# Inverse sums turned in 32x32 blocks, a root on GpSimd, idle products and new orders in an attention and feed-forward layer

## The chip, the cores and the metric

The kernel runs on one core of one Trainium2 chip. The metric is the device time of one execution in microseconds (us), the median of several runs. Engines are named as in the profile: PE (TensorE) multiplies matrices, DVE (VectorE), ACT (ScalarE) and POOL (GpSimd) work element by element, SP (SyncE) issues the DMAs. Each engine runs its own list of instructions in order; semaphores tie the lists together.

## The reference

The layer takes x of 4 batches x 256 tokens x 256 and adds to it an attention and a sparse feed-forward branch, both fed by the same layer norm:

```python
xn = _layernorm(x, axis=-1)
x = x + _L0_attn_ref(xn, w_aq, w_ak, w_av, w_ao) + _L0_ffn_ref(xn, w_gate, w_up, w_down)
```

Attention has 4 groups of 4 heads of width 128: queries, keys and values are projected, queries and keys rotated by position (cos, sin), scores masked causally, put through a softmax, applied to the values and projected back by `w_ao`. The feed-forward branch forms `silu(xn w_gate) * (xn w_up)` of width 1024, keeps of every 4 neighbours the two that are largest in magnitude and multiplies by `w_down`.

## The kernel before

Float32 accuracy is made of three faster products: each operand is split into a high part and a remainder (`_hi`, `_lo`), and `product` (L894) adds hi x hi, hi x lo and lo x hi. ACT casts the high parts (`split_hi`, `p_high`, `heads_high`, `keys_high`, `queries_high`), and a second engine subtracts to get the remainders: DVE for probabilities and values (`p_low`, `values_low`), POOL for keys, queries, heads and most weights (`keys_low`, `queries_low`, `heads_low`, `split_lo`). Weights arrive raw in tiles that later hold something else, are split once, and stay in SBUF.

A batch has 256 tokens, two tiles of 128. For each of 4 groups `g` the steps are: `queries` (PE) into two PSUM banks; `rotate` (DVE, three multiplications for each bank, L668 to L670) and `rotary_sums` (POOL, L349); `scores` (PE); `maxima` (DVE); `exponentials` (ACT), which also gives the row sums; `transpose_p` (PE) in three blocks, each followed by `p_high` and `p_low`; `weigh_values` (PE); `scale_heads` (DVE, L713), which multiplies by the inverse sums; `heads_high`, `heads_low`; `project_heads` (PE) into the bank `acc`. The feed-forward half of width 512 (`a` is 0 or 1) runs between: `gate_and_up` (PE), `silu` (ACT), `hidden` (DVE), `magnitudes` (ACT), `compare_members` and `keep_two_of_four` (DVE, L735 to L745), then `project_down` (PE, L1038) into the same `acc`.

`scale_heads` needs the inverse of a row's sum along the free axis of every partition, while the sums lie one to a partition. `invert_sums` (L689) therefore writes 8 inverses for each of 128 tokens, SP stores them in DRAM (`spread_inverses`, L253) and loads them back, broadcast to all partitions. In `inv_row` the inverses of one head then stand 8 floats apart.

The norm's root is ACT's `sqrt` (L424) and DVE's reciprocal, refined by one Newton step (`inverse_roots`, L632): once for batch 0 at the start, once for the other three near the end of batch 0.

The order of work is written by hand, engine by engine: `first_batch` (with the loads and splits of the weights), `batch(it)` in a loop of three, and `after_batches`. The end of batch `it - 1` runs inside `batch(it)`: its group 3, its second `project_down` and so on. Two PSUM banks (`pj`) take all projections in turn; `bank_free` (L888) makes PE wait until the user two uses earlier has read its bank. The loads of SP stand in one queue (`LOADS`, `first_batch` L289), and one that has to wait for its place holds up all behind it.

Of the kernel before, what the change touches and what calls it, by code (L numbers as in the profile page):

```python
# [18 lines left out]
def layer_program(nc, x, w_aq, w_ak, w_av, w_ao, w_gate, w_up, w_down, cos, sin, identity, causal, out):  # L19
# [13 lines left out]
    ROPE = 2 + 2 * G  # L33

# [20 lines left out]
    with ExitStack() as ctx:  # L55
# [3 lines left out]
        def sem(name):  # L59
            return ctx.enter_context(nc.semaphore(name))  # L60
# [19 lines left out]
        std = sb("std", [P, B * TT])  # L80
# [13 lines left out]
        row_inv = sb("row_inv", [P, 2, TT * H])  # L94
        inv_row = sb("inv_row", [P, 2, P, TT * H])
# [54 lines left out]
        p_exp = sem("p_exp")  # L150
        inv_ready = sem("inv_ready")
# [20 lines left out]
        def wait_count(eng, signal, it, per, count):  # L172

            value = it * per + count
            if not isinstance(value, int) or value > 0:
# [9 lines left out]
                  inv_row[:, 0].rearrange("p q s -> p (q s)"), inv_row[:, 1].rearrange("p q s -> p (q s)"),  # L185
# [57 lines left out]
        inverse_rows = nc.dram_tensor("inverse_rows", (2, P, TT * H), F32, kind="Internal").ap()  # L243
# [8 lines left out]
        def _(sp):  # L252
            def spread_inverses(it, g):  # L253
# [35 lines left out]
            def first_batch():  # L289
# [883 lines left out]
```

## Time and profile before

| | us |
|---|---|
| median of 3 runs | 337.29 (336.16 to 337.74) |
| the profiled execution | 337.77 |
| its span, first to last instruction | 336.0 |
| PE busy | 303.6 (90%) |
| DVE busy | 274.5 (82%) |
| ACT busy | 187.3 (56%) |
| POOL busy | 152.7 (45%) |

The profile's span ends 1.8 us before the execution's own time. The first batch takes the first 78.66 us, each of the three loop batches about 76, the tail 29.6; a stage is taken to begin where PE begins the first scores of `scores(it - 1, 3)`. A busy time counts every moment at which an instruction of that engine is under way. The granted clock of PE has two levels: 1.00 is 2.4 GHz, 0.50 is 1.2 GHz.

### The profile page before, as it was taken

The page shows a single profiled execution, that of the slowest core. Times are in us where ns is not written, and L with a number is a line of the kernel's source. Part 1 is how long each engine was busy: PE and PEld are TensorE (multiplying, and loading weights), DVE is VectorE, ACT ScalarE, POOL GpSimd, SP SyncE. Part 2 cuts the span into 40 slices and gives each one's busy share as a digit, 9 for nine tenths or more (in the row PEclk, how much of TensorE's full clock was granted, in tenths as well). Part 3 has the DMA queues.
Part 4 walks back from the last instruction along what each step waited for, and adds up shares of the span by engine and source line. Part 5 has one row for each costly group of instructions (what it writes and reads, how often), then busy time and mean ns, then how long its engine had stood idle before and what let it go on. Part 6 is the DMA issues. An engine that isn't in the chain of part 4 may idle for free.

```text
span 336.0 us, 6088 instructions
## 1 busy us (share of the span) xinstructions
PE 303.6 (90%) x2132; PEld 278.1 (83%) x2132; DVE 274.5 (82%) x432; ACT 187.3 (56%) x455; POOL 152.7 (45%) x115
## 2 busy tenths in 40 slices
PE   1849999499989999989999999989999999989795
PEld 0749789499978998979988998979988998978784
DVE  4698887958999696987999696987999696987851
ACT  3838986547542566476552566476552566476521
POOL 0797797334375434334175434334174534334022
PEclk9978999789999999999999999999999999999999
DMA  7955132302000210013000210013000110023010
GB/s 234 357 142 189 64 126 73 117 2 62 2 0 3 63 66 0 2 63 94 0 0 0 62 63 0 0 63 94 0 0 0 62 63 0 0 63 94 2 63 31
DMA packets 17086, 19.52 MB, mean 58 GB/s; under 512 B 2992, under 2 KB 13744, under 8 KB 17072
## 3 DMA queue, kind: packets, MB, share of 16 engines
q1 hardware_dynamic: 17072, 19.34, 18.4%
q8 instruction: 8, 0.13, 0.2%
q14 instruction: 6, 0.05, 0.1%
HBM read 18.22 MB, written 1.11 MB: 58 GB/s over the span
## 4 chain that ended last, share of the span: by engine, by line
PE 32%; issue 27%; POOL 20%; DVE 16%; ACT 2%; DMA 2%; POOLq 0%; SPq 0%; DVEq 0%; ACTq 0%
PE banks L896 8%; PE banks L898 7%; PE banks L897 7%; POOL ot_lo L366 5%; POOL qt L349 5%; PE banks L1038 4%; POOL kt L349 3%; POOL kt_lo L355 3%; DVE heads_t L713 2%; POOL q L360 2%; DVE rot L669 2%; PE banks L1001 2%; DMA ident<-in_identity_dram 2%; DVE rot L668 1%; DVE qt L670 1%
## 5 line engine op out<-in xcount | busy, mean ns | idle before, releaser
L349 POOL TENSOR_TENSOR qt<-qt,rot 128x512 f32<-128x512 f32 x32 | 41.5, 1297 | 67.0 <-DVE qt L670 66.8
L366 POOL TENSOR_TENSOR ot_lo<-heads_t,ot_hi 128x512 fp32r<-128x512 f32 x32 | 41.6, 1312 | 60.4 <-ACT ot_hi L473 60.4
L466 ACT CAST pt_hi<-banks 128x512 fp32r<-128x512 f32 x48 | 28.1, 589 | 31.8 <-PE banks L1001 31.3
L713 DVE TENSOR_TENSOR heads_t<-banks,inv_row 128x512 f32<-128x512 f32 x32 | 36.5, 1152 | 5.7 <-PE banks L898 5.7
L896 PE MATMUL banks<-wo_hi,ot_hi 128*128 128x256 f32 x128 | 37.4, 292 | 1.8 <-POOL ot_lo L366 1.8
L896 PE MATMUL banks<-xt_hi,wq_hi 128*128 128x256 f32 x128 | 37.5, 293 | 0.5 <-DVE kt L670 0.5
L720 DVE TENSOR_TENSOR hid<-banks,hid 128x256 f32<-128x256 f32 x32 | 13.6, 424 | 29.5 <-ACT hid L480 29.4
L445 ACT ACTIVATE p<-banks,neg_max 128x128 f32<-128x128 f32 x64 | 22.6, 367 | 25.8 <-DVE neg_max L682 25.7
L898 PE MATMUL banks<-wo_hi,ot_lo 128*128 128x256 f32 x128 | 36.0, 281 | 0.0
L897 PE MATMUL banks<-wo_lo,ot_hi 128*128 128x256 f32 x128 | 36.0, 281 | 0.0
L897 PE MATMUL banks<-xt_lo,wq_hi 128*128 128x256 f32 x128 | 36.0, 281 | 0.0
L898 PE MATMUL banks<-xt_hi,wq_lo 128*128 128x256 f32 x128 | 36.0, 281 | 0.0
L1001 PE MATMUL banks<-ident,p 128*128 128x128 f32 x192 | 28.6, 277 | 7.8 <-DVE pt_lo L698 7.7
L698 DVE TENSOR_TENSOR pt_lo<-banks,pt_hi 128x512 fp32r<-128x512 f32 x48 | 32.3, 681 | 2.7 <-ACT pt_hi L466 2.6
L460 ACT ACT_TABLE_LOAD x26 | 33.4, 1283 | 1.2 <-PEq L1164 0.7
L473 ACT CAST ot_hi<-heads_t 128x512 fp32r<-128x512 f32 x32 | 19.4, 619 | 23.5 <-DVE heads_t L713 23.5
L1038 PE MATMUL banks<-wd,hid 128*128 128x256 f32 x128 | 31.5, 397 | 0.0
L668 DVE TENSOR_TENSOR rot<-banks,sin_t 64x512 f32<-64x512 f32 x40 | 27.7, 693 | 4.5 <-PE banks L898 3.2
L455 ACT ACTIVATE p<-banks,neg_max 128x256 f32<-128x256 f32 x64 | 29.6, 489 | 2.4 <-PE banks L1001 1.5
L1001 PEld LDWEIGHTS banks<-ident,p 128*128 128x128 f32 x192 | 22.3, 142 | 10.0 <-DVE pt_lo L698 8.8
L669 DVE TENSOR_TENSOR rot<-banks,sin_t 64x512 f32<-64x512 f32 x40 | 27.3, 684 | 0.5
L1038 PEld LDWEIGHTS banks<-wd,hid 128*128 128x128 f32 x128 | 24.9, 201 | 3.3
(118 smaller groups left out, 951.6 us busy)
## 6 DMA issues: line engine op xcount, KB each, us to landing
inv_row<-inverse_rows SPq DMA_DIRECT2D x16, 512.0 KB, 3.7
x_sb<-in_L_attn_x_dram SPq DMA_DIRECT2D x4, 256.0 KB, 6.8
wd<-in_L_ffn_w_gate_dram SPq DMA_DIRECT2D x2, 512.0 KB, 6.1
inv_row<-in_L_attn_w_aq_dram SPq DMA_DIRECT2D x2, 512.0 KB, 6.5
wd<-in_L_ffn_w_down_dram SPq DMA_DIRECT2D x1, 1024.0 KB, 4.9
stage<-in_L_attn_w_ao_dram SPq DMA_DIRECT2D x2, 512.0 KB, 3.5
out_dram<-x_sb SPq DMA_DIRECT2D x4, 256.0 KB, 4.1
p<-in_L_attn_w_ak_dram SPq DMA_DIRECT2D x1, 512.0 KB, 3.9
```

The source lines that it names most:

```text
L349: pool.tensor_tensor(target, target, rot[:, i], ALU.add).then_inc(rope_done, 1)
L366: pool.tensor_tensor(ot_lo[:, t], heads_t[:, t], ot_hi[:, t].bitcast(F32), ALU.subtract).then_inc(o_ready, 1)
L460: act.preload_act_table_set(name)
L668: dve.tensor_tensor(rot[0:HALF, i], src[HALF:D], over_heads(sin_t[HALF:D], 2), ALU.mult)
L669: dve.tensor_tensor(rot[HALF:D, i], src[0:HALF], over_heads(sin_t[0:HALF], 2), ALU.mult)
L698: dve.tensor_tensor(pt_lo[:, j], tp[(5 * g + j) % 2].rearrange("p (h q) -> p h q", h=H), pt_hi[:, j].bitcast(F32), ALU.subtract).then_inc( ...
L713: dve.tensor_tensor(heads_t[:, t], tp[(5 * g + 3 + t) % 2].rearrange("p (h q) -> p h q", h=H), inv_row[:, g % 2].rearrange("p q (t h) -> p ...
L896: pe.matmul(out, left_hi, right_hi, start=start, stop=False, skip_group_check=shared)
L897: pe.matmul(out, left_hi, right_lo, start=False, stop=False, skip_group_check=shared)
L898: return pe.matmul(out, left_lo, right_hi, start=False, stop=stop, skip_group_check=shared)
L1001: last = pe.transpose(tp[(5 * g + j) % 2][:, h * P:(h + 1) * P], p[:, h], ident[:])
L1038: pe.matmul(acc[:, t * M:(t + 1) * M], hid[:, r, t * P:(t + 1) * P], wd[:, a, r], start=False, stop=False, skip_group_check=True)
```

## The change

1. **Inverse sums.** The 8 inverses of a token are written into a row of 32 (`row_inv`), DVE turns each 32x32 block (`row_inv_t`), SP stores 128 x 32 floats, and the load back takes 4 runs of 1 KB for each partition where it took one of 4 KB. In `inv_row` 32 neighbouring tokens of one head now stand side by side, and `scale_heads` reads runs of 32.
2. **The root.** POOL computes `var_eps ** -0.5` (`inverse_root`); ACT's `sqrt`, its two table loads and DVE's reciprocal go.
3. **Idle products.** PE multiplies a tile of zeros into `acc`: 18 products of 512 columns ahead of the first transposes, 4 between `queries(0, 0)` and `gate_and_up(0, 0)`. DVE fills the tile.
4. **Orders.** New orders of loads, splits and steps on all engines.

```diff
-    LOADS = [K_W, O0_W, Q0_W, GATE0_W, UP0_W, V_W, Q1_W, GATE1_W, Q2_W, UP1_W, Q3_W, O2_W, O1_W, O3_W]
+    LOADS = [K_W, O0_W, Q0_W, GATE0_W, Q1_W, UP0_W, V_W, UP1_W, GATE1_W, Q2_W, O2_W, Q3_W, O1_W, O3_W]
...
-                sp.dma_start(inverse_rows[g % 2], row_inv[:, g % 2]).then_inc(inv_stored, 16)
+                sp.dma_start(inverse_rows[g % 2], row_inv_t[:, g % 2]).then_inc(inv_stored, 16)
...
+                rows = inverse_rows[g % 2].rearrange("(k s) q -> k (s q)", s=BLOCK)[:, 0:TT * H * BLOCK]
+                sp.dma_start(inv_row[:, g % 2], rows.unsqueeze(0).broadcast_to([P, P // BLOCK, TT * H * BLOCK])
+                             ).then_inc(inv_loaded, 16)
...
                 load(Q0_W)
                 load(GATE0_W)
+                load_x(3)
+                load(Q1_W)
                 load(UP0_W)
                 load(V_W)
-                load_x(3)
-                load_x(2)
-                load(Q1_W)
+                load(UP1_W)
                 load_x(1)
                 load(GATE1_W)
+                load_x(2)
                 load(Q2_W)
...
+            def inverse_root(n):
+                pool.wait_ge(var_ready, n + 1)
+                pool.tensor_tensor(rstd0[:, tiles_of[n]], var_eps[:, tiles_of[n]], minus_half[:, tiles_of[n]], ALU.pow
+                                   ).then_inc(root_ready, 1)
...
@@ gpsimd, batch @@
                 rotary_sums(it, 0)
-                heads_low(it - 1, 2)
+                heads_low(it - 1, 2, (0,))
+                keys_low(it)
                 rotary_sums(it, 2)
+                heads_low(it - 1, 2, (1,))
                 queries_low(it, 0)
-                keys_low(it)
                 rotary_sums(it, 4)
...
+            def fill_warm():
+                dve.memset(warm[:], 0.0)
+                dve.memset(minus_half[:], -0.5)
+                dve.memset(row_inv[:], 1.0).then_inc(warm_ready, 1)
...
-                dve.reciprocal(row_inv[:, g % 2], row_sum[:, g % 2].rearrange("p t h -> p (t h)")).then_inc(inv_ready, 1)
+                dve.reciprocal(row_inv[:, g % 2, 0:TT * H], row_sum[:, g % 2].rearrange("p t h -> p (t h)")
+                               ).then_inc(row_inverted, 1)
+                dve.wait_ge(row_inverted, n + 1)
+                dve.transpose(row_inv_t[:, g % 2], row_inv[:, g % 2]).then_inc(inv_ready, 1)
...
-                    dve.tensor_tensor(heads_t[:, t], tp[(5 * g + 3 + t) % 2].rearrange("p (h q) -> p h q", h=H),
-                                      inv_row[:, g % 2].rearrange("p q (t h) -> p t h q", t=TT)[:, t], ALU.mult
+                    dve.tensor_tensor(heads_t[:, t].rearrange("p h (k q) -> p h k q", q=BLOCK),
+                                      tp[(5 * g + 3 + t) % 2].rearrange("p (h k q) -> p h k q", h=H, q=BLOCK),
+                                      inv_row[:, g % 2].rearrange("p k (t h q) -> p t h k q", t=TT, h=H)[:, t], ALU.mult
                                       ).then_inc(o_scaled, 1)
@@ vector, first_batch @@
                 compare_members(0, 0)
-                invert_sums(0, 1)
-                maxima(0, 2, (0,))
+                maxima(0, 2, (1,))
+                p_low(0, 1, (0,))
                 keep_two_of_four(0, 0)
-                p_low(0, 1, (0,))
-                maxima(0, 2, (1,))
                 p_low(0, 1, (1,))
...
+            def warm_up(products):
+                pe.wait_ge(warm_ready, 1)
+                for _ in range(products):
+                    pe.matmul(acc, warm[:, 0:P], warm[:], start=True, stop=True)
...
@@ tensor, first_batch @@
+                warm_up(18)
                 transpose_xn(0)
                 keys(0)
                 queries(0, 0)
+                warm_up(4)
                 gate_and_up(0, 0, (0, 1))
...
@@ tensor, batch @@
                 queries(it, 0)
-                transpose_p(it - 1, 3, (0,))
+                transpose_p(it - 1, 3, (0, 1))
                 project_heads(it - 1, 2, (0,))
-                transpose_p(it - 1, 3, (1,))
+                queries(it, 1)
+                transpose_p(it - 1, 3, (2,))
+                scores(it, 0, (0,))
+                weigh_values(it - 1, 3, (0,))
                 project_heads(it - 1, 2, (1,))
-                transpose_p(it - 1, 3, (2,))
-                weigh_values(it - 1, 3, (0,))
-                scores(it, 0, (0,))
-                queries(it, 1)
                 scores(it, 0, (1,))
+                weigh_values(it - 1, 3, (1,))
                 project_down(it - 1, 1)
-                weigh_values(it - 1, 3, (1,))
```

**POOL at the start of the program.** The lines that end in `_lo` are the remainders of weights (`wo`, `wq`, `wu`, `wg`), those on `kt` and `qt` the rotary sums. Before:

```order
L340 TENSOR_TENSOR wo_lo<-heads_t,wo_hi 128x1024
L343 TENSOR_TENSOR wq_lo<-hid,wq_hi 128x512 x2
L349 TENSOR_TENSOR kt<-kt,rot 128x512 x2
L343 TENSOR_TENSOR wu_lo<-wd,wu_hi 128x512 x2
L349 TENSOR_TENSOR qt<-qt,rot 128x512 x2
L343 TENSOR_TENSOR wq_lo<-inv_row,wq_hi 128x512 x4
L349 TENSOR_TENSOR qt<-qt,rot 128x512 x2
L343 TENSOR_TENSOR wg_lo<-wd,wg_hi 128x512 x2
```

With the change:

```order
L355 TENSOR_TENSOR rstd<-var_eps,minus_half 128x2
L347 TENSOR_TENSOR wo_lo<-heads_t,wo_hi 128x1024
L350 TENSOR_TENSOR wq_lo<-hid,wq_hi 128x512 x2
L361 TENSOR_TENSOR kt<-kt,rot 128x512 x2
L350 TENSOR_TENSOR wu_lo<-wd,wu_hi 128x512 x2
L350 TENSOR_TENSOR wq_lo<-inv_row,wq_hi 128x512 x2
L361 TENSOR_TENSOR qt<-qt,rot 128x512 x2
L355 TENSOR_TENSOR rstd<-var_eps,minus_half 128x6
L347 TENSOR_TENSOR wo_lo<-wd,wo_hi 128x1024
L350 TENSOR_TENSOR wg_lo<-wd,wg_hi 128x512 x2
```

The root stands ahead of all, and the remainder of the second queries' weights (`wq_lo<-inv_row`) has moved ahead of the rotary sums of the first queries (`qt<-qt,rot`).

**DVE in a loop batch, from the second remainder of the probabilities of group 3 (L698) on.** L735 to L745 are `keep_two_of_four`, L692 inverts sums, L682 is the maxima of the next group's first tile. Before:

```order
L698 TENSOR_TENSOR pt_lo<-banks,pt_hi 128x512
L735 TENSOR_TENSOR mag<-beats 128x512
L736 TENSOR_TENSOR mag<-beats 128x512
L738 TENSOR_TENSOR beats<-mag 128x256
L741 TENSOR_TENSOR mag<-mag,beats 128x2x256
L742 TENSOR_TENSOR mag<-mag,beats 128x512
L745 SCALAR_TENSOR_TENSOR hid<-mag,hid 128x256 x4
L697 REGISTER_ALU
L698 TENSOR_TENSOR pt_lo<-banks,pt_hi 128x512
L692 RECIPROCAL row_inv<-row_sum 128x8
L681 ISA
L682 TENSOR_REDUCE neg_max<-banks 128x4
```

With the change (L718 is the old L698, L756 to L766 the old L735 to L745, L699 the maxima):

```order
L718 TENSOR_TENSOR pt_lo<-banks,pt_hi 128x512
L717 REGISTER_ALU
L718 TENSOR_TENSOR pt_lo<-banks,pt_hi 128x512
L698 ISA
L699 TENSOR_REDUCE neg_max<-banks 128x4
L756 TENSOR_TENSOR mag<-beats 128x512
L757 TENSOR_TENSOR mag<-beats 128x512
L759 TENSOR_TENSOR beats<-mag 128x256
L762 TENSOR_TENSOR mag<-mag,beats 128x2x256
L763 TENSOR_TENSOR mag<-mag,beats 128x512
L766 SCALAR_TENSOR_TENSOR hid<-mag,hid 128x256 x4
L702 REGISTER_ALU
```

The third remainder and the first maxima have moved ahead of `keep_two_of_four`, and the inverse of the sums has left this place.

## Rows read from the trace of the kernel before

**Rows 1.** Stretches: width, busy PE PEld DVE ACT POOL, clock, DMA share, GB/s.
```profile
0.00:78.66 78.66, 60.74 (x371) 54.70 (x371) 60.43 (x106) 49.05 (x95) 47.99 (x36) 0.91 0.45 139
78.66:155.34 76.68, 73.65 (x538) 67.75 (x538) 66.32 (x103) 42.60 (x112) 34.08 (x26) 1.00 0.13 39
155.34:230.88 75.54, 73.29 (x537) 67.73 (x537) 65.16 (x99) 41.95 (x111) 31.57 (x25) 1.00 0.10 31
...
306.45:336.00 29.55, 22.56 (x154) 20.15 (x153) 17.44 (x26) 11.76 (x29) 7.39 (x6) 0.99 0.09 28
```

**Rows 2.** Waits of PE: who waited for whom, us in total, times, longest.
```profile
PE banks L1001 <- DVE pt_lo L698: 7.7, 5, 4.2
PE banks L907 <- DMA ident<-in_identity_dram: 7.4, 1, 7.4
PE banks L896 <- DVE qt L670: 4.8, 8, 0.9
PE banks L896 <- POOL wu_lo L343: 4.1, 1, 4.1
```

**Rows 3.** PE alone, same columns: keys(0), gate_and_up(0, 0), and keys, project_down of batch 2.
```profile
9.46:14.91 5.45, 5.45 (x24) 1.00 1.10 356
22.90:28.36 5.46, 5.46 (x25) 0.50 0.77 237
...
161.20:164.13 2.93, 2.93 (x28) 1.00 0.00 0
182.54:185.81 3.27, 3.27 (x18) 1.00 0.24 59
```

**Rows 4.** POOL, start of the program: start, us, line, tiles, [idle before].
```profile
12.33 2.54 POOL L343 TENSOR_TENSOR wq_lo<-hid,wq_hi 128x512 fp32r<-128x512 f32 x2
...
19.10 3.69 POOL L343 TENSOR_TENSOR wu_lo<-wd,wu_hi 128x512 fp32r<-128x512 f32 x2
...
25.94 2.98 POOL L343 TENSOR_TENSOR wq_lo<-inv_row,wq_hi 128x512 fp32r<-128x512 f32 x2
```

**Rows 5.** ACT, start of the program.
```profile
0.74 1.28 ACT L460 ACT_TABLE_LOAD   x1 [0.74 <-PEq L1164]
...
14.53 2.08 ACT L422 CAST wu_hi<-wd 128x1024 fp32r<-128x1024 f32 x1
```

**Rows 6.** DVE by line: count, busy us, mean ns, idle before.
```profile
L713 DVE TENSOR_TENSOR heads_t<-banks,inv_row 128x512 f32<-128x512 f32 x32 | 36.5, 1152 | 5.7 <-PE banks L898 5.7
...
L670 DVE TENSOR_TENSOR qt<-banks,cos_t 128x512 f32<-128x512 f32 x32 | 22.1, 692 | 0.4
...
L692 DVE RECIPROCAL row_inv<-row_sum 128x8 f32<-128x8 f32 x16 | 3.1, 191 | 0.0
```

**Rows 7.** DVE, both keep_two_of_four of the batch that begins at 155.34.
```profile
175.30 0.52 DVE L735 TENSOR_TENSOR mag<-beats 128x512 bf16<-128x512 bf16 x1
...
181.82 0.68 DVE L698 TENSOR_TENSOR pt_lo<-banks,pt_hi 128x512 fp32r<-128x512 f32 x1
...
211.61 0.41 DVE L735 TENSOR_TENSOR mag<-beats 128x512 bf16<-128x512 bf16 x1
...
217.04 0.68 DVE L698 TENSOR_TENSOR pt_lo<-banks,pt_hi 128x512 fp32r<-128x512 f32 x1
```

**Rows 8.** POOL under the first of them.
```profile
177.71 2.90 POOL L355 TENSOR_TENSOR kt_lo<-kt,kt_hi 128x512 fp32r<-128x512 f32 x2
```

**Rows 9.** DMA of 37 to 43, an inverse pair.
```profile
DMA packets 288, 0.53 MB, mean 88 GB/s; under 512 B 160, under 2 KB 160, under 8 KB 288
...
inv_row<-inverse_rows SPq DMA_DIRECT2D x1, 512.0 KB, 3.5
```

**Rows 10.** DMA of 51 to 56, one piece of weights.
```profile
DMA packets 528, 0.52 MB, mean 105 GB/s; under 512 B 16, under 2 KB 528, under 8 KB 528
...
stage<-in_L_attn_w_ao_dram SPq DMA_DIRECT2D x1, 512.0 KB, 3.4
```

**Rows 11.** PE in the tail.
```profile
312.75 0.66 PE L1001 MATMUL banks<-ident,p 128*128 128x128 f32 x4 [2.50 <-DVE pt_lo L698]
```

More of the change, by code:

```diff
@@ L813, in batch @@
                 scale_heads(it - 1, 2)
+                invert_sums(it - 1, 3)
                 rotate_queries(it, 0)
-                p_low(it - 1, 3, (0, 1))
+                p_low(it - 1, 3)
+                maxima(it, 0, (0,))
                 keep_two_of_four(it - 1, 1)
-                p_low(it - 1, 3, (2,))
-                invert_sums(it - 1, 3)
-                maxima(it, 0)
+                maxima(it, 0, (1,))
                 rotate_queries(it, 1)
-                scale_heads(it - 1, 3, (0,))
@@ L822, in batch @@
-                hidden(it, 0, (0,))
+                scale_heads(it - 1, 3)
                 invert_sums(it, 0)
-                scale_heads(it - 1, 3, (1,))
+                hidden(it, 0, (0, 1))
+                maxima(it, 1, (0,))
                 p_low(it, 0, (0,))
-                hidden(it, 0, (1,))
-                maxima(it, 1)
                 values_low(it)
-                p_low(it, 0, (1,))
+                maxima(it, 1, (1,))
                 rotate_queries(it, 2)
-                hidden(it, 0, (2, 3))
@@ L832, in batch @@
-                p_low(it, 0, (2,))
+                p_low(it, 0, (1, 2))
+                hidden(it, 0, (2,))
+                invert_sums(it, 1)
                 scale_heads(it, 0, (0,))
+                hidden(it, 0, (3,))
+                scale_heads(it, 0, (1,))
+                maxima(it, 2, (0,))
                 compare_members(it, 0)
+                p_low(it, 1, (0,))
                 add_residual(it - 1)
-                scale_heads(it, 0, (1,))
+                p_low(it, 1, (1,))
                 keep_two_of_four(it, 0)
-                p_low(it, 1, (0,))
@@ L850, in batch @@
                 scale_heads(it, 1, (1,))
+                hidden(it, 1, (3,))
             def after_batches():
+                maxima(B - 1, 3, (0,))
                 compare_members(B - 1, 1)
-                maxima(B - 1, 3)
                 p_low(B - 1, 2, (0, 1))
                 keep_two_of_four(B - 1, 1)
+                maxima(B - 1, 3, (1,))
+                p_low(B - 1, 2, (2,))
+                scale_heads(B - 1, 2, (0,))
                 invert_sums(B - 1, 3)
-                scale_heads(B - 1, 2, (0,))
@@ L859, in after_batches @@
-                p_low(B - 1, 2, (2,))
                 scale_heads(B - 1, 2, (1,))
@@ L1119, in after_batches @@
+                scores(B - 1, 3, (1,))
+                transpose_p(B - 1, 2, (2,))
                 weigh_values(B - 1, 2, (0,))
```

231 lines of the change are left out of this document (118 added, 113 removed).

## The prediction, made before the changed kernel ran

> **What bounds the kernel now.** I read the stretches first [rows 1]. PE is busy for 73.3 of the 75.5 us of a loop batch and DVE for 65.2, so in the loop PE is the bound and only 2.25 us a batch can be had from its waits. The first batch is another matter: PE is busy for 60.7 of 78.7 us, at a mean granted clock of 0.91. The tail has 7 us without PE. Then the waits of PE [rows 2]: 7.4 us for the identity at the start, 4.1 for POOL's remainder of the first up weights (`wu_lo`), 4.2 in one piece for a remainder of probabilities on DVE, and many short ones for a PSUM bank that DVE's rotation has not read yet (4.8 in 8 waits). Last the pace of PE [rows 3]: `keys(0)` makes 24 products in 5.45 us (0.227 each), the same step in batch 2 takes 2.93. The first `gate_and_up` took 5.46 at granted clock 0.50. For `keys(0)` the row says 1.00; I go by the pace, which is that of the 0.50 stretch.
>
> So the reader should see three stages: a start bound by weights and a slow clock, a loop bound by PE itself, and a tail that is a chain of handovers. The sum is made against the profiled execution (337.77); the median shown, 337.29, lies 0.48 below it.
>
> **The start.** The idle products can begin once DVE has filled the tile. ACT's first instruction stands at 0.74 [rows 5]; with a fill of about half a microsecond I put the first product at 1.3 (an estimate). At half pace 512 columns take 2 x 0.227 = 0.454, so 18 take 8.2 and end at 9.5. At full pace (2.93 / 24 = 0.122 for 256 columns) 18 take 4.4 and end at 5.7. In [rows 3] each slow stretch lasts some 5.5 us, so I let 12 run at half pace and 6 at full, which ends at 8.2. The transposes began at 7.4 when the identity had come [rows 2], so they slip by 0.8, with ends of 0 and 2.1. `keys(0)` then runs 2.5 us faster. But `queries(0, 0)` needs `wq_lo`, whose POOL work ended at 12.33 + 2.54 = 14.87 [rows 4], just where the slow keys ended (14.91). That chain starts behind the same transposes and gets no faster. **Price of the first idle products: between 0 and +2, and no gain by itself.**
>
> POOL's root is not in the trace. Its nearest neighbours are ACT's root with its table load of 1.28 [rows 5], which leave, and POOL's whole 128x512 operations of about 1.3 [rows 4]; 128x2 elements should take less. From 0.1 to 1.3 us it fits in the time until the transposes begin, so I take 0. The second root has a whole batch of cover.
>
> The first up weights now stand behind 768 KB more in SP's queue (`load_x(3)`, Q1). At 356 GB/s [rows 3] that is 2.2 us, so ACT's cast goes from 14.53 [rows 5] to 16.7 and ends at 18.8. POOL's remainder, 3.0 to 3.7 [rows 4], ends at 21.8 to 22.5 instead of 22.79: `gate_and_up(0, 0)` starts 0.3 to 1.0 earlier. If the clock stays up, its products save another 2.5. Most of that does not reach the next step: the rotary sums of the first queries now stand on POOL behind the remainder of Q1 (2.98 [rows 4]), so `scores(0, 0)` gets its last operand at about 22.2 + 2.7 + 2 x 1.3 = 27.5, against PE's 28.4. The same count for the next splits leaves under 1 us. I take -0.6 up to the third queries.
>
> From there `p_low(0, 1)` is ahead of `keep_two_of_four`, so PE's 4.2 us wait goes, and with it the slow clock behind it, some 2 us of the 0.91 in [rows 1]. Late next is `project_down(0, 0)`: its hidden values come when `keep_two_of_four` (5.4 [rows 7]) is done, and by my count PE is there 1.5 to 2 us earlier. Net -4. **First batch: -4.5.** Ends: -10.5 (all idle time but the 7.4 at the start) and +2 (the idle products' slip, nothing else won).
>
> **The loop.** `scale_heads` takes 1152 ns, reading one inverse in 8 floats. The same shape from PSUM with a dense table takes 692 (`qt`, L670) [rows 6]. With runs of 32 I take 0.69, so DVE loses 8 x 0.46 = 3.7 us a batch. Added are 4 turns of 128x32, which the trace does not show: between a reciprocal of 128x8 (0.19) and a 128x512 operation (0.69) [rows 6]. I take 0.2, as they are nearer in size to the former. Net -2.9 a batch on an engine that is not the bound.
>
> The load of inverses keeps its bytes but takes 1 KB runs. The nearest row is a piece of weights in such runs: 528 packets, 3.4 us to landing, against 3.5 for 288 packets [rows 9, 10]. I take 0. The Trainium skill (DMA: Bandwidth & Descriptors, Why small descriptors are slow) holds against this that each packet costs about 3 cycles of the bus beside its 32-byte beats; that would be 35 for 32, an estimate of 0.1 us here. The trace shows no such loss, and the load has several us of slack in either case.
>
> What the new order does is seen around `project_down(it - 1, 1)`, in us after the batch's first scores. Before, `keep_two_of_four` ran from 19.96 to 26.5 (175.30 to 181.82 less 155.34 [rows 7]) and PE came at 27.2 (182.54 [rows 3]): no wait. Now DVE has the third remainder ahead of it. This waits for ACT's cast of the third block, whose transposes stand on PE behind `queries(it, 1)` and end at about 21. So: cast 21.7, remainder 22.4, maxima 23.0, then 5.4 for `keep_two_of_four`: 28.4. PE, by adding its blocks, comes at 27.3 and waits 1.1. Maxima (1.2) and six rotations of about 0.7 follow, so the second bank is free at 33.8; PE's second `gate_and_up` asks at 33.2 and waits 0.6. Later `keep_two_of_four(it, 0)` ends at about 63.6 and PE asks at 62.9: 0.7. New waits are 2.4 in all against 2.25 removed, an even exchange. My count ignores overlaps like the 0.07 at 181.82, where the next operation begins before the one ahead has ended [rows 7], and they add up over some 40 DVE instructions. I take **-1.0 a batch, -3.0**, between 0 by the count and -2.25 by the floor. On the other side a batch could lose 1. The first loop batch is 1.1 longer than the second [rows 1]; I count half of that as won, **-0.5**.
>
> **The tail.** The new order puts `keep_two_of_four` ahead of the second maxima, and PE waits for it for about 3.1 where it waited 2.5 [rows 11]. The last `scale_heads` is 0.5 shorter and lies on the path. **0**, ends -1.5 and +1.
>
> Sum: -4.5 - 3.0 - 0.5 = -8.0, so 329.8 for the profiled execution, **329.3 as a median**.
>
> **The rivals.**
> - *All waits go.* PE's work hardly changes, so the floor is what counts: -8 in the first batch, -2.25 x 3 - 1 in the loop, -1.5 in the tail: 320.5. For it: DVE has 2.9 us a batch less to do. Against it: the waits counted above.
> - *Feeders hold the first batch and the loop trades waits.* Weights, casts and POOL end when they did: -1 in all, 336.5, no change by a measurement (one tells about 0.5%, or 1.7 us, from nothing). For it: PE's start is set by POOL's chain [rows 4].
> - *The strided read is not what costs.* Then `scale_heads` stays at 1.15 and DVE gets 3.7 back a batch, of which the 0.9 ahead of the first rotation and half a microsecond more lie on the counted path: +1.4 x 4, so 335. Against it: L670 [rows 6].
> - *Slower: POOL blocks `keep_two_of_four`.* The first one took 6.5 us and the second 5.4, and under the first POOL ran two subtractions (177.71, 2.90 [rows 7, 8]): 1.1 us. In the new order POOL's `queries_low(it, 0)` ends by my count at 22.7, 0.3 before `keep_two_of_four` starts, and `heads_low(it, 0)` 0.9 before the second. If both collide, each project_down comes 1.1 later: +2.2 x 3 in the loop on the even exchange, +1.1 in batch 0, which leaves -3.4 there: 337.3 + 6.6 - 3.4 = 340.5. It decides at 0.3 us.
>   The Trainium skill (SBUF — State Buffer, Who interferes with whom) states such a lock: a VectorE instruction with two SBUF inputs and a GpSimd instruction that reads SBUF exclude each other for the whole instruction. By that rule, the trace agrees (the 1.1 us), and it cuts both ways, as `keys_low` has moved out of the first one's way.
>
> **Chances.** Forecast 0.60, all waits go 0.17, feeders 0.11, strided read 0.06, slower 0.06. Faster by over 0.5%: 0.60 + 0.17 + 0.06 = 0.83; same 0.11; slower 0.06. The range: from the low side of the forecast and the near half of the first rival, 321, to the feeders' 336.5.
>
> **What would show it.** L733 (the old L713) at about 0.69 us. `keys(0)` at 2.9 us, yet `queries(0, 0)` no earlier than 14.9. No wait of 4 us in batch 0. Loop batches of 74 to 75 us with waits of PE ahead of both `project_down`. It is wrong if the loop batches fall to 73 (then the count of waits failed), if the first batch is not 3 us shorter (feeders), or if `keep_two_of_four` takes 6.5 again.

## The result, and the profile after

The changed kernel takes **318.09 us** (median of 4, 316.82 to 319.41) beside 337.2 for the kernel before: ratio 0.944, 95% interval 0.939 to 0.948. The forecast was 329.3 with a range down to 321.0, so it missed: the gain is 19 us instead of 8.

Below are the stretches of the changed kernel (width, busy PE PEld DVE ACT POOL, clock, DMA share, GB/s), cut as in [rows 1]: at PE's first product of `scores(it - 1, 3)`.

```profile
0.00:74.10 74.10, 60.84 (x392) 50.35 (x393) 54.36 (x109) 46.54 (x93) 49.18 (x39) 1.00 0.52 150
74.10:146.78 72.68, 71.71 (x538) 67.54 (x538) 58.22 (x107) 42.31 (x110) 33.21 (x26) 1.00 0.14 37
146.78:218.19 71.41, 71.41 (x538) 67.49 (x536) 58.38 (x104) 41.93 (x110) 30.90 (x25) 1.00 0.16 34
290.07:317.60 27.53, 22.36 (x151) 19.61 (x148) 14.68 (x27) 11.90 (x30) 7.01 (x6) 1.00 0.12 37
```

The first batch lost 4.6 us (forecast 4.5), each loop batch 3.7 to 4.1 (forecast 1.0, and 1.5 for the first), the tail 2.0 (forecast 0). So the loop holds most of the error, the tail the rest. In loop batch 2 PE is busy in all of the 71.41 us; it was 73.29 busy of 75.54. But for 0.9 us in the first loop batch, the waits of PE that are left (total, times, longest) lie in the first batch and the tail, as against [rows 2]:

```profile
PE banks L917 <- POOL wu_lo L350: 3.1, 1, 3.1
PE banks L917 <- POOL wq_lo L350: 2.7, 2, 2.4
...
PE banks L1064 <- DVE hid L766: 1.2, 2, 1.0
```

Next, DVE in one `keep_two_of_four` of a loop batch, which answers to [rows 7] (start, duration, line), and POOL around the same time:

```profile
169.64 0.42 DVE L756 TENSOR_TENSOR mag<-beats 128x512 bf16<-128x512 bf16 x1
169.97 0.42 DVE L757 TENSOR_TENSOR mag<-beats 128x512 bf16<-128x512 bf16 x1
170.42 0.42 DVE L759 TENSOR_TENSOR beats<-mag 128x256 bf16<-128x256 f32 x1
170.88 0.42 DVE L762 TENSOR_TENSOR mag<-mag,beats 128x512 bf16<-128x512 bf16 x1
171.22 0.42 DVE L763 TENSOR_TENSOR mag<-mag,beats 128x512 bf16<-128x512 bf16 x1
171.68 1.43 DVE L766 SCALAR_TENSOR_TENSOR hid<-mag,hid 128x256 f32<-128x256 bf16 x4
```

```profile
168.43 1.30 POOL L372 TENSOR_TENSOR q<-qt,q 128x512 fp32r<-128x512 f32 x1
176.45 1.28 POOL L361 TENSOR_TENSOR qt<-qt,rot 128x512 f32<-128x512 f32 x1 [6.72 <-DVE qt L685]
```

The step takes 3.47 us to the end of its last operation, all eight times. POOL's `queries_low` ends 0.09 us after it has begun, and POOL is idle from there on. In the kernel before it took 6.6 and 5.5 in each loop batch. I had called the 5.4 there (start to start of what follows) its undisturbed size. But POOL worked under this second one too, which [rows 8] leave out; DVE first, then POOL:

```profile
212.84 1.40 DVE L741 TENSOR_TENSOR mag<-mag,beats 128x512 bf16<-128x512 bf16 x1
214.16 1.50 DVE L742 TENSOR_TENSOR mag<-mag,beats 128x512 bf16<-128x512 bf16 x1
```

```profile
212.56 2.82 POOL L366 TENSOR_TENSOR ot_lo<-heads_t,ot_hi 128x512 fp32r<-128x512 f32 x2 [4.26 <-ACT ot_hi L473]
```

The 3.46 us copy in that kernel's own tail, with POOL idle, I had not looked at. What made the step longer stands most plainly in batch 0 of the kernel before, DVE first, then POOL:

```profile
56.42 0.41 DVE L735 TENSOR_TENSOR mag<-beats 128x512 bf16<-128x512 bf16 x1
56.75 2.61 DVE L736 TENSOR_TENSOR mag<-beats 128x512 bf16<-128x512 bf16 x1
59.40 1.38 DVE L738 TENSOR_TENSOR beats<-mag 128x256 bf16<-128x256 f32 x1
60.82 1.37 DVE L741 TENSOR_TENSOR mag<-mag,beats 128x512 bf16<-128x512 bf16 x1
62.11 0.41 DVE L742 TENSOR_TENSOR mag<-mag,beats 128x512 bf16<-128x512 bf16 x1
```

```profile
56.54 2.54 POOL L340 TENSOR_TENSOR wo_lo<-stage,wo_hi 128x1024 fp32r<-128x1024 f32 x1 [2.14 <-ACT wo_hi L422]
59.05 2.86 POOL L355 TENSOR_TENSOR kt_lo<-kt,kt_hi 128x512 fp32r<-128x512 f32 x2
```

L736 begins under `wo_lo`, which ends at 59.08, and ends 0.28 us later (59.36). L738 and L741 end 0.28 us behind the two halves of `kt_lo` (60.50, 61.90). An operation that needs 0.42 ends only behind POOL's whole operation. So this `keep_two_of_four` took 7.57 us.

By the Trainium skill (SBUF — State Buffer, Who interferes with whom), a VectorE instruction with two SBUF inputs contends with a GpSimd instruction that reads SBUF, by an exclusive lock in which the order of issue decides who is blocked, and not with one that only writes. The trace agrees, with 2.61, 1.38 and 1.37 us where 0.42 is the free duration.

The other sizes, DVE by line (busy us, mean ns), against [rows 6]:

```profile
L733 DVE TENSOR_TENSOR heads_t<-banks,inv_row 128x512 f32<-128x512 f32 x32 | 21.4, 685 | 4.7 <-issue 2.5 <-DMA inv_row<-inverse_rows 1.6 <-PE banks L919 0.6
...
L712 DVE STREAM_TRANSPOSE row_inv_t<-row_inv 128x32 f32<-128x32 f32 x16 | 3.4, 212 | 0.5
```

And the start, POOL, against [rows 4], with PE's `keys(0)` and `gate_and_up(0, 0)` (width, busy, clock, DMA share, GB/s), against [rows 3]:

```profile
12.40 2.50 POOL L350 TENSOR_TENSOR wq_lo<-hid,wq_hi 128x512 fp32r<-128x512 f32 x2
...
18.09 3.76 POOL L350 TENSOR_TENSOR wu_lo<-wd,wu_hi 128x512 fp32r<-128x512 f32 x2
...
26.96 1.71 POOL L355 TENSOR_TENSOR rstd<-var_eps,minus_half 128x6 f32<-128x6 f32 x1
```

```profile
9.58:12.59 3.01, 3.01 (x24) 1.00 1.09 344
21.96:25.02 3.06, 3.06 (x24) 1.00 0.97 280
```

### The profile page after: what moved, and what is told of

It is laid out like the page before. It is cut to its first block, busy times and chain, and to the rows that moved or that the text cites. A ratio compares the mean times of both kernels' runs of the same rounds, so it can differ in the third digit from the quotient of the medians.

```text
span 317.6 us, 6161 instructions
## 1 busy us (share of the span) xinstructions
PE 298.2 (94%) x2153; PEld 273.0 (86%) x2154; DVE 244.4 (77%) x449; ACT 184.8 (58%) x452; POOL 151.7 (48%) x117
## 4 chain that ended last, share of the span: by engine, by line
PE 69%; DVE 8%; DMA 8%; ACT 7%; POOL 5%; issue 2%; ACTq 0%; DVEq 0%; SPq 0%
PE banks L917 17%; PE banks L918 17%; PE banks L919 17%; PE banks L1064 7%; PE banks L1027 5%; PE banks L993 3%; DMA inv_row<-inverse_rows 3%; DMA wd<-in_L_attn_w_ao_dram 2%; PE banks L924 2%; DMA stage<-in_L_attn_w_ao_dram 2%; ACT L472 2%; POOL wo_lo L347 2%; DVE pt_lo L718 1%; ACT p L467 1%; POOL wu_lo L350 1%
## 5 line engine op out<-in xcount | busy, mean ns | idle before, releaser
L378 POOL TENSOR_TENSOR ot_lo<-heads_t,ot_hi 128x512 fp32r<-128x512 f32 x32 | 42.4, 1328 | 56.8 <-ACT ot_hi L485 56.6
L718 DVE TENSOR_TENSOR pt_lo<-banks,pt_hi 128x512 fp32r<-128x512 f32 x48 | 32.2, 683 | 13.1 <-ACT pt_hi L478 13.1
L917 PE MATMUL banks<-xt_hi,wq_hi 128*128 128x256 f32 x128 | 36.1, 282 | 2.7 <-POOL wq_lo L350 2.7
L741 DVE TENSOR_TENSOR hid<-banks,hid 128x256 f32<-128x256 f32 x32 | 13.3, 421 | 25.0 <-ACT hid L492 24.9
L1064 PE MATMUL banks<-wd,hid 128*128 128x256 f32 x128 | 30.0, 381 | 1.2 <-DVE hid L766 1.2
L1027 PE MATMUL banks<-ident,p 128*128 128x128 f32 x192 | 27.5, 273 | 3.6 <-ACT p L467 1.2
L1064 PEld LDWEIGHTS banks<-wd,hid 128*128 128x128 f32 x128 | 23.8, 190 | 4.9 <-DVE hid L766 1.7
L684 DVE TENSOR_TENSOR rot<-banks,sin_t 64x512 f32<-64x512 f32 x40 | 27.3, 683 | 0.5
L917 PEld LDWEIGHTS banks<-xt_hi,wq_hi 128*128 128x128 f32 x128 | 24.1, 188 | 3.5 <-POOL wq_lo L350 3.3
L492 ACT ACTIVATE hid<-banks 128x256 f32<-128x256 f32 x32 | 12.1, 385 | 25.2 <-PE banks L919 25.2
```

What stands on the lines that cost most here:

```text
L378: pool.tensor_tensor(ot_lo[:, t], heads_t[:, t], ot_hi[:, t].bitcast(F32), ALU.subtract).then_inc(o_ready, 1)
L718: dve.tensor_tensor(pt_lo[:, j], tp[(5 * g + j) % 2].rearrange("p (h q) -> p h q", h=H), pt_hi[:, j].bitcast(F32), ALU.subtract).then_inc( ...
L917: pe.matmul(out, left_hi, right_hi, start=start, stop=False, skip_group_check=shared)
L1027: last = pe.transpose(tp[(5 * g + j) % 2][:, h * P:(h + 1) * P], p[:, h], ident[:])
L1064: pe.matmul(acc[:, t * M:(t + 1) * M], hid[:, r, t * P:(t + 1) * P], wd[:, a, r], start=False, stop=False, skip_group_check=True)
```

## The experiments

The theory was that POOL's reads of SBUF lengthened `keep_two_of_four` in the kernel before, and that the new order of POOL ended this. The rivals: the cheaper `scale_heads`, the new order on PE and DVE, the clock. Medians are in us, ratios (with 95% interval) to the kernel before in the same job; widths of batches come from each run's trace, cut as above.

**Is it POOL's order?**

```diff
 # e1_pool_back: POOL's loop, in the changed kernel
-                heads_low(it - 1, 2, (0,))
-                keys_low(it)
+                heads_low(it - 1, 2)
                 rotary_sums(it, 2)
-                heads_low(it - 1, 2, (1,))
                 queries_low(it, 0)
+                keys_low(it)
...
-                heads_low(it, 0, (0,))
                 queries_low(it, 2)
-                heads_low(it, 0, (1,))
+                heads_low(it, 0)
```

> The changed kernel (318.1 us) with GpSimd's order in the loop put back, all else as changed. Theory (GpSimd's subtractions and VectorE's keep_two_of_four exclude each other, and the new order took that away): queries_low(it, 0) and keys_low stand behind the second rotary sums again and run under keep_two_of_four(it - 1, 1), which goes from 3.4 to 5 to 6.5 us, its mag <- mag, beats operations from 0.42 to 1.4 us; loop batches 73.5 to 76, time 324 to 332. Rival (the cheaper scale_heads gave the loop its time, GpSimd's order matters little): batches under 72, time 317 to 320.

329.72, ratio 0.977 (0.973 to 0.981); loop batch 2 is 75.87 wide, 4.46 more. `keep_two_of_four(it - 1, 1)` takes 5.30, 1.83 longer. The second one stays at 3.47, so there it is not POOL's order that ended the block. Little of the 1.83 reaches PE, which waits 0.4 for `hid` in this batch. Its larger wait is for `kt_lo`, which now comes last (same columns as the stretches above):

```profile
173.99:176.01 2.02, 0.00 (x0) 0.01 (x1) 2.02 (x2) 1.18 (x8) 1.78 (x2) 1.00 0.00 0
176.01:179.00 2.99, 2.99 (x15) 2.90 (x16) 2.66 (x8) 0.00 (x0) 0.00 (x0) 0.51 0.00 0
```

PE stood still for 2.02 us, and the next 2.99 us ran at granted clock 0.51 (the 1.2 GHz level). The other 2.1 us are busy time (73.47 instead of 71.41), some 1.5 of it by that clock (an estimate: half of the 2.99). So in the changed kernel POOL's order is worth as much as the loop gained, but mostly by `kt_lo`; the lock's price can't be read from this run.

**Is it the lock?** Two kernels put idle work of POOL under one `keep_two_of_four` of each loop batch, once with reads of SBUF, once with writes.

```diff
 # e6_lock_read and e6_lock_write: POOL's loop, behind queries_low(it, 0) (shortened)
+                pool.wait_ge(pair_ready, it * A)
 # e6_lock_read
+                for half in range(2):
+                    pool.tensor_tensor(stage[half], fixed, fixed, ALU.subtract)   # 128x512 each
 # e6_lock_write
+                pool.tensor_tensor(minus_half[:, 0:1], fixed, fixed, ALU.subtract)
+                pool.memset(stage[:], 0.0)                                        # 128x1024
```

> The changed kernel with two idle GpSimd subtractions of 128x512 (SBUF to SBUF, result unused) that wait for the first pair of sums of keep_two_of_four(it - 1, 1) and so run under the rest of it. Theory (the lock): the two mag <- mag, beats operations behind them and the first hid <- mag, hid go from 0.42 to 1.3 to 1.5 us each, this keep_two_of_four from 3.4 to 5.5 to 6.5; kept 2 to 3 us later against 1 us of margin, so 1 to 2.5 us a batch: 321 to 326. Rival (no lock, the slow operations of before had another cause): durations stay at 0.42 and the time at 318.

> The same place, but GpSimd writes only (one small subtraction of 128x1 to take the wait, then a memset of 128x1024, result unused). Theory (the lock needs GpSimd to read SBUF): keep_two_of_four stays at 3.4 to 3.8 us and the time at 317 to 319.5. Rival (any GpSimd work on SBUF slows VectorE): as with the reads, 5 us or more and 321 to 326.

With reads, 323.05 (0.957, 0.953 to 0.961); with writes, 319.18 (0.946, 0.941 to 0.950), as the changed kernel. DVE and POOL with reads:

```profile
170.91 1.15 DVE L770 TENSOR_TENSOR mag<-mag,beats 128x512 bf16<-128x512 bf16 x1
171.99 1.26 DVE L771 TENSOR_TENSOR mag<-mag,beats 128x512 bf16<-128x512 bf16 x1
173.28 1.43 DVE L774 SCALAR_TENSOR_TENSOR hid<-mag,hid 128x256 f32<-128x256 bf16 x4
```

```profile
170.50 2.46 POOL L378 TENSOR_TENSOR stage<-wo_hi 128x512 f32<-128x512 f32 x2 [0.73 <-DVE mag L765]
```

and with writes:

```profile
172.14 0.42 DVE L770 TENSOR_TENSOR mag<-mag,beats 128x512 bf16<-128x512 bf16 x1
```

```profile
171.76 0.95 POOL L378 MEMSET stage<- 128x1024 f32 x1
```

Reads make the step 5.04 us, and loop batch 2 72.98; writes leave 3.47 and 71.43. The zeros take 0.95 us where the reads take 2.46, but they lie over both `mag<-mag,beats`, which keep their 0.42. With reads PE now waits 0.8 for `hid` and 0.3 for a bank, and is busy 0.5 longer (71.94). That the batch grows by the same 1.57 us as the step is chance, as some of the step's growth is covered: in the changed kernel it ends 0.7 us before `project_down` begins (173.11, 173.79). I had expected 5.5 to 6.5 for the step, and 1 us of cover.

**The same from the other side.** The kernel before, with its orders as they were, but POOL's remainders filled with zeros instead of subtracted. This leaves out the remainders of keys, queries and heads (in `k1_before_fill` in the loop only; in `k2_before_fill_all` everywhere, and that of the O1 weights too).

```diff
 # k1_before_fill: POOL's keys_low, queries_low, heads_low in the loop of the kernel before (shortened)
-                    pool.tensor_tensor(lo, raw, hi.bitcast(F32), ALU.subtract)
+                    pool.tensor_tensor(lo[:, 0:1, 0:1], raw[:, 0:1, 0:1], hi[:, 0:1, 0:1].bitcast(F32), ALU.subtract)
+                    pool.memset(lo[:, 0:1, 1:].bitcast(F32), 0.0)
+                    pool.memset(lo[:, 1:].bitcast(F32), 0.0)
 # k2_before_fill_all: the same in every batch, and in split_lo(O1_W)
```

> The kernel before, where in the loop GpSimd's three kinds of subtraction (kt_lo, q1_lo, ot_lo) are left out but for a 128x1 piece that takes the wait; the rest of each remainder is filled with zeros, which reads no SBUF. The output so lacks these remainders. Theory (the lock held both keep_two_of_four of the loop): they take 3.4 to 3.8 us where they took 6.6 and 5.5, and loop batches fall by 1.5 to 3.5 us with all orders as before: 327 to 333. Rival (TensorE's and VectorE's new orders ended the waits, the lock was hidden): 3.5 us each, but batches still 75 or more, 335 to 338.

> As k1_before_fill, with the same zero fill in batch 0 and in the tail, and for the remainder of the O1 weights, which blocked keep_two_of_four(0, 0) in the kernel before (so ot_lo, kt_lo, q1_lo of every batch and wo_lo of O1 are left out). Theory (the 4.2 us wait of batch 0 was the lock too, 7.57 us for keep_two_of_four(0, 0) instead of 3.5): that wait falls under 1 us, batch 0 from 77.1 to 72 to 74 us, and the whole to 321 to 324.5. Rival (that wait is VectorE's order, as the prediction had it): keep_two_of_four(0, 0) at 3.5, but TensorE still waits 2 us or more for pt_lo, 325 to 327.5.

`k1_before_fill` takes 326.74 (0.972, 0.969 to 0.975) and `k2_before_fill_all` **319.42** (0.948, 0.946 to 0.951). The stretches of the second, to set against [rows 1]:

```profile
0.00:70.76 70.76, 57.62 (x372) 52.31 (x373) 55.39 (x106) 48.62 (x95) 43.72 (x48) 0.98 0.49 155
70.76:144.20 73.44, 72.61 (x538) 67.76 (x538) 60.78 (x103) 42.72 (x112) 25.61 (x55) 1.00 0.13 41
144.20:217.00 72.80, 72.31 (x538) 67.74 (x538) 60.12 (x99) 41.97 (x111) 23.08 (x53) 1.00 0.10 33
```

The steps take 3.47 to 3.58 (in `k1_before_fill` all but that of batch 0, which stays at 7.59). A loop batch falls by 2.7 us in both, with no other edit, and batch 0 by 7.9 in the second, to a width below my expectation. There DVE's `pt_lo` of 57.56 is done ahead of PE, which does not wait for it any more. So all but 1 to 2 us of the change's gain can be had in the kernel before without any of its orders. This is an upper bound for the lock, as the fill also makes POOL's own work shorter (the two `kt_lo` take 1.5 us here instead of 2.86). With it go two waits of PE for POOL's own results, 3.3 of the 17.7 us; in the kernel before they were

```profile
PE banks L896 <- POOL ot_lo L366: 1.8, 3, 0.7
PE banks L978 <- POOL kt_lo L355: 1.5, 3, 0.5
```

**The turn.** Undone in the changed kernel, and put alone into the kernel before.

```diff
 # e3_strided: the changed kernel with row_inv, inverse_rows and inv_row as before
-                dve.transpose(row_inv_t[:, g % 2], row_inv[:, g % 2]).then_inc(inv_ready, 1)
...
-                                      inv_row[:, g % 2].rearrange("p k (t h q) -> p t h k q", t=TT, h=H)[:, t], ALU.mult
+                                      inv_row[:, g % 2].rearrange("p q (t h) -> p t h q", t=TT)[:, t], ALU.mult
 # e7_before_turn: the same lines the other way, in the kernel before
```

> The changed kernel with the inverse sums stored, loaded and read as before (no turn, one inverse in 8 floats). Theory (the lock's end gave most): scale_heads back at 1.15 us, VectorE 2.9 us a batch longer, but it has 13 us a batch to spare and kept comes 1 us early, so PE loses 0 to 1.3 us a batch: 318 to 322. Rival (the turn gave most of the loop's 4.1 us a batch): 2.5 us or more a batch back, 326 or more. The load of inverses lands in 3.7 us again instead of 5.0 on either.

> The kernel before with the turned inverses alone (row_inv filled with ones once, no other edit). Theory (the lock held the loop): scale_heads 0.69, but both keep_two_of_four still 6.6 and 5.5 us and PE's work the same, so 0.3 to 1.5 us a batch: 332 to 336.5. Rival (the turn alone carries the loop): 3 us or more a batch, 326 or less. The load of inverses lands in 5 us instead of 3.7; if that is on the path there, the time rises above 337.5.

320.98 (0.952, 0.948 to 0.955) and 332.7 (0.989, 0.985 to 0.992). Undone, a loop batch grows by 1.3 us; alone, it shrinks by 0.8. `scale_heads` is 1130 ns and 679 ns in them. The turn is a minor part: 2.9 us when it is taken out, 4.6 by itself.

**The idle products and the swap in batch 0.**

```diff
 # e4_no_idle: the changed kernel, PE's first batch
-                warm_up(18)
...
-                warm_up(4)
 # e11_keep_first: the changed kernel, DVE's first batch
-                p_low(0, 1, (0,))
                 keep_two_of_four(0, 0)
+                p_low(0, 1, (0,))
```

> The changed kernel without the 18 and the 4 idle products. Forecast of the prediction (no gain by themselves at keys(0), some at the first gate_and_up): keys(0) at half pace again (5.4 us instead of 3.0), hidden behind POOL's wq_lo at 14.9; gate_and_up(0, 0) at half pace, 2 us longer, partly hidden by the waits for the rotary sums of the first queries: 318.5 to 320.5. Rival (they keep the clock for the whole first batch): two or more stretches of batch 0 at half pace, 321 to 325. Rival (nothing): 317 to 318.4.

> The changed kernel with keep_two_of_four(0, 0) ahead of p_low(0, 1) in the first batch, as in the kernel before. The prediction credited the end of a 4.2 us wait to that swap. If the swap is what ended it, TensorE waits 2 us or more for pt_lo or hid around 62 us: 320 to 322. Theory by the rows (in the kernel before this keep_two_of_four took 7.57 us because GpSimd's subtractions blocked it, and TensorE's new order asks later): no wait over 0.7 us there, 317 to 319.

318.38 (0.946, 0.942 to 0.949) without idle products: no difference. `keys(0)` takes 5.49 at half pace, and `queries(0, 0)` starts at 14.85 all the same; `gate_and_up(0, 0)` takes 5.46. `scores(0, 0)` then starts at 28.17 instead of 25.76, yet batch 0 ends no later (72.68, against 74.10): what the idle products win is lost in waits behind it (PE waits 2.3 us for ACT's `p` in the changed kernel, 0.2 here). Swapped back, 319.16 (0.950, 0.944 to 0.956), and PE waits for neither `pt_lo` nor `hid` there. The swap was not what ended the 4.2 us.

**The load of inverses.** Stored in another order, it reads 4 KB for each partition in one run.

```diff
 # e8_dense: the changed kernel
-                sp.dma_start(inverse_rows[g % 2], row_inv_t[:, g % 2]).then_inc(inv_stored, 16)
+                sp.dma_start(inverse_rows[g % 2].rearrange("s (k q) -> k s q", q=BLOCK), row_inv_t[:, g % 2]
+                             ).then_inc(inv_stored, 16)
...
+                rows = inverse_rows[g % 2, 0:TT * H].rearrange("s q -> (s q)")
```

> The changed kernel with the turned inverses stored in another order, so that the load reads one run of 4 KB for each partition instead of four of 1 KB, and scale_heads reads them dense. If the runs are what made the load slower, it lands in 3.5 to 3.9 us instead of 5.0; the store scatters 128 bytes each as before. Theory (the load has slack in the new order): 316.8 to 318.5. Rival (its 1.3 us are on the path): 0.5 us or more a batch, 316 or less.

> The kernel with the dense 4 KB load once more, beside the changed kernel on the same chip. If its 1.3 us a load are on no path in the loop: within 1.5 us of the changed kernel, most of it in the first batch. If they are: 2 us or more below it.

> The changed kernel as it is, as the measure for the other two: 317 to 319.

The load's rows (KB, median us to landing), first in the changed kernel, then here:

```profile
inv_row<-inverse_rows SPq DMA_DIRECT2D x16, 512.0 KB, 5.0
```

```profile
inv_row<-inverse_rows SPq DMA_DIRECT2D x16, 512.0 KB, 3.5
```

316.27 (0.938, 0.934 to 0.942), and again 315.3 (0.937, 0.935 to 0.939) beside 318.87 (0.947, 0.945 to 0.950) for the changed kernel, on the same chip, where the intervals do not overlap. It is faster, against what I held likely. Loop batches 2 and 3 stay at 71.43 and 71.87. The tail, where the last load has nothing beside it, falls from 27.54 to 26.87 (DVE waits 0.4 for `inv_row` instead of 1.6); the rest lies in batch 0 and the first loop batch. Batch 0 differs by up to 2 us between traces of kernels with the same start, so their share is left open.

By the Trainium skill (DMA: Bandwidth & Descriptors, Why small descriptors are slow) each packet has a fixed cost, which speaks for the longer runs. The trace agrees in the direction (5.0 us in 1 KB runs, 3.5 in 4 KB; 3.7 and 5.0 in `e3_strided` and `e7_before_turn`), not in the size: the prediction's estimate was 0.1 us. Nor is the length of the runs alone the cause, as a piece of weights in 1 KB runs landed in 3.4 us [rows 10]. What makes this broadcast load slower in short runs stays open.

**The rest of the loop.** PE's 256-column products with `xt` are 118.3 ns apart in the kernel before, 114 to 116 in the changed one. `std` is gone, so `xt` and what follows lie 32 bytes lower. The addresses in the table are worked out from the sizes of the tiles ahead of `xt`.

```diff
 # e10_shift32
+        gap0 = sb("gap0", [P, 8])      # behind rstd: all later tiles 32 bytes higher
 # i3_aligned, and i4_dense_aligned on e8_dense
+        gap0 = sb("gap0", [P, 16])     # behind rstd
+        gap1 = sb("gap1", [P, 40])     # behind row_sum
 # j1_dense_apart64, on e8_dense
+        gap0 = sb("gap0", [P, 16])     # ahead of q1
+        gap1 = sb("gap1", [P, 24])     # behind row_sum
```

> The changed kernel with an unused tile of 32 bytes for each partition where std stood, so that every tile behind it, xt_hi and xt_lo first, lies 32 bytes higher, as in the kernel before. The products with xt (keys, queries, gate_and_up) are 118.3 ns apart in the kernel before and 114 to 116 in the changed one. Theory (the address of xt sets that): they go back to 118, loop batches from 71.42 to 72.0 to 72.4, 2 to 4 us in all: 320 to 322. Rival (TensorE's new order does it): 114 to 116 ns and 71.4 us a batch, 317 to 318.8.

> The changed kernel with two unused tiles (64 and 160 bytes for each partition) so that all large tiles begin at the same address modulo 128. If the address theory holds and covers every operand, the products of project_heads and of the last scores (118.2 ns apart) fall to about 114 too, 0.5 us a batch: 315.5 to 317.5. If only xt matters, or addresses do not matter: 71.4 us a batch, 317 to 318.8.

> The kernel with the dense 4 KB load of inverses (316.3 us) with the same two unused tiles. With the address theory over all operands 314 to 316, without it 315.5 to 317.5. A candidate to beat both kernels.

> The kernel with the dense 4 KB load of inverses, and two unused tiles (64 and 96 bytes) so that the two operands of every product lie 64 bytes apart modulo 128: stationary q1 against kt, ot against wo, v against pt, hid against wd as wq against xt already. So far products 64 apart were 114 to 116 ns from one to the next, 32 or 96 apart 118.3, at the same offset 118.7 to 119.9. If the distance of the two operands is what counts: project_heads from 118.2 to 114 to 116, the split scores from 118.2 to 114 to 116, 0.3 to 0.6 us a batch, 314 to 315.8. If only xt's own address counts: 71.4 us a batch as without, 315.8 to 317.5.

| run | us, ratio (interval) | xt, modulo 128 | queries, ns apart | loop batch 2, us |
|---|---|---|---|---|
| before | 337.2 | 96 | 118.4 | 75.54 |
| changed | 318.09, 0.944 (0.939 to 0.948) | 64 | 114.9 | 71.41 |
| e10_shift32 | 319.8, 0.950 (0.946 to 0.954) | 96 | 118.4 | 71.77 |
| i3_aligned | 322.0, 0.957 (0.953 to 0.960) | 0 | 119.9 | 72.33 |
| i4_dense_aligned | 318.53, 0.946 (0.942 to 0.949) | 0 | 119.9 | 72.33 |
| j1_dense_apart64 | 315.92, 0.938 (0.934 to 0.942) | 64 | 115.6 | 71.33 |

The address does count: 0.36 us a batch for 32 bytes and 0.92 for 64. Both are net, as all later tiles move too. In `e10_shift32` the 96 products of `project_heads` in a batch go from 118.2 to 115.6 ns, which gives back some 0.25 us (an estimate), so `xt` alone costs nearer 0.6. `i3_aligned` and `i4_dense_aligned` were expected to gain or to stay, and lost. That it is the distance to the other operand, which lies at 0 modulo 128 for the queries, is not borne out: `j1_dense_apart64` puts all pairs 64 apart and moves a batch by no more than 0.1 us. What the address does stays open.

**The start.** O0 was moved back behind V in SP's queue and on ACT and POOL; then POOL's second root put ahead of its remainder, on the dense load.

```diff
 # i1_start: POOL's first batch, in the changed kernel
-                split_lo(O0_W)
                 split_lo(Q0_W)
                 rotary_sums(0, 0)
                 split_lo(UP0_W)
-                split_lo(Q1_W)
                 rotary_sums(0, 2)
+                split_lo(Q1_W)
+                split_lo(O0_W)
                 inverse_root(1)
 # i5_dense_start: on e8_dense, inverse_root(1) ahead of split_lo(O0_W)
```

> The changed kernel with O0 moved back in the start: SP's queue loads Q0, GATE0, UP0, Q1, V ahead of O0 and x3, ScalarE and GpSimd split in that order, and GpSimd makes the rotary sums of the first queries ahead of Q1's remainder. By the rows of the changed kernel queries(0, 0) starts at about 12.7 instead of 14.96, gate_and_up(0, 0) at 19 to 20.5 instead of 21.96, scores(0, 0) at 22.5 to 24 instead of 25.76: 314.5 to 316.5, if nothing else holds the first batch. Rival (the splits or the x loads that come later hold it): 317 to 319.

> The kernel with the dense 4 KB load (315.3 us) with the start of i1_start, and GpSimd's second inverse root ahead of O0's remainder, so that this remainder no longer blocks VectorE's wv_lo (2.84 us in i1_start instead of 0.68). If that block held i1_start's gain back: 312.5 to 314.5. If other feeders hold batch 0: 314.8 to 316.5.

`i1_start` takes 318.51 (0.945, 0.942 to 0.949): nothing gained. `scores(0, 0)` starts at 25.07, not 22.5 to 24, as `wu_lo` still ends at 20.88 and `gate_and_up(0, 0)` takes 4.29 us at a lower clock. The lock costs DVE 2.2 us besides, and PE waits 1.9 for `hid` behind it:

```profile
26.08 3.44 DVE L627 TENSOR_TENSOR wv_lo<-stage,wv_hi 128x512 fp32r<-128x512 f32 x2
```

```profile
26.10 2.87 POOL L347 TENSOR_TENSOR wo_lo<-heads_t,wo_hi 128x1024 fp32r<-128x1024 f32 x1
```

In `i5_dense_start` the pair of `wv_lo` takes 1.28, that wait is gone, batch 0 is 71.47, and the time 314.82 (0.934, 0.932 to 0.937). It is the lowest median here, but only 0.5 us below the dense kernel, with overlapping intervals. So the block was not all that held `i1_start` back: other feeders take over, and PE now waits 0.9 and 1.2 for ACT's `p`.

## Why the prediction was wrong

- **The step that failed is the size of `keep_two_of_four`, 5.4 us.** It is 3.47. The prediction's own count shows what hung on that: it starts at 23.0 after the batch's first scores (22.9 in the trace) and PE asks at 27.3 (27.0), so both ends were counted well. With 3.47 it ends 1.9 us sooner than counted, and the three waits of 1.1, 0.6 and 0.7 us all go. Loop batches 2 and 3 have none.
- **The same size made the wrong rival.** "POOL blocks `keep_two_of_four`" had the right mechanism, with the price 6.5 - 5.4 = 1.1 us, and priced only new collisions. That the old ones end was named in its last sentence and given no term in any sum. Their price was 3.1 and 2.1 us (6.59 and 5.53 less 3.47), and it had been paid in every batch already. That no new one came was close: `queries_low` was to end 0.3 us before the step begins, and ended 0.09 after.
- **The floor.** "Only 2.25 us a batch can be had" took PE's busy 73.29 as fixed. In `k2_before_fill_all` the same products at the same addresses are busy for 72.31, so about 1 us of the busy time went with the waits; the address gave another 0.36, or some 0.6 for `xt` alone (`e10_shift32`). The remainder, 0.3 to 0.5 us, is not settled. Of the 4.1 us that loop batch 2 lost, the fill alone gives 2.7, the turn 0.8 to 1.3 and the address 0.4; that they add up is not shown.
- **First batch.** -4.5 forecast, -4.6 measured: the agreement is luck, as the account was wrong. I gave the 4.2 us to DVE's swap, but the wait goes without the swap when POOL no longer blocks DVE (`k2_before_fill_all`), and does not come back when the swap is undone (`e11_keep_first`). `project_down(0, 0)` waits 0.24 where I had 1.5 to 2, again for the 5.4. The two pairs of `scores(0, 0)` came at 25.76 and 26.89, sooner than the 27.5 counted.
- **Right:** the idle products (1.3 to 8.2 forecast, 1.29 to 8.11 run) give nothing by themselves; `keys(0)` at 3.0 (2.9 forecast); `queries(0, 0)` no earlier than 14.9 (14.96); `wu_lo` at 21.8 to 22.5 (21.85, though the cast ended at 17.98, 0.8 sooner than counted, and POOL, busy with the keys until 18.1, then took 3.76); `scale_heads` at 0.69; the turn at 0.2. POOL's first root took 0.72, inside its bounds.
- **The load of inverses** was taken as unchanged; it went from 3.7 to 5.0 us (medians of all), and that has a price in the tail.
- **Tail:** PE waits 1.0 for `keep_two_of_four`, not 3.1; the same size a third time.

The sum with 3.47 in it: -6.2 in the first batch, -2.25 a batch, -0.5 and -2 in the tail give 322. The loop gave 4.6 us more than that, by the floor that was none, and the first batch 1.6 less.

## What to carry to other kernels

Before a duration is called undisturbed, look for the shortest copy of the same instruction in the trace, and lay the other engine's rows beside each long one: a VectorE operation whose end follows GpSimd's by the same 0.28 us each time, as here, is waiting, though the profile counts it as busy. Where the two share work on SBUF, what GpSimd does beside a VectorE step can set its time (3.47 to 7.57 us here), and a cheap trial that makes GpSimd write instead of read bounds the price from above before any order is changed. And a bound from an engine's busy time is no floor while that engine still waits (73.29 us here, then 72.31 and 71.41).

## What was not expected of the hardware

- The lock also holds for f32 subtractions of VectorE (a `wv_lo` pair 3.44 us instead of 1.28), not for those that read one operand from PSUM: `pt_lo` keeps a mean of 680 to 684 ns with and without POOL's work beside it, in the kernel before as in the changed one.
- Behind a wait of 2.02 us the next 2.99 us ran at granted clock 0.51 in `e1_pool_back`; in the changed kernel PE was idle for 3.11 us by the rows (18.84 to 21.96, behind the idle products, of which three of four are recorded) and the next stretch ran at 1.00.
- The distance between the queries' products changed with the address of `xt`, their moving operand: 114.9, 118.4 and 119.9 ns at 64, 96 and 0 modulo 128.
- GpSimd's power of 128x6 takes 1.71 us, of 128x2 0.72.
